# Four slots instead of two for the gathered rows and indices of a graph network's second layer

## The chip, the cores and the metric

One core of one Trainium2 chip runs the whole program. The metric is the device time of one execution in microseconds. An execution is compared with others of the same kernel and with those of the changed kernel on the same chip.

## The reference

Four layers of graph network run one after the other on 6250 nodes with 128 features and 106250 edges sorted by destination (two random directions and the self loops). Each layer normalises the node rows, applies a relu, and sums something over the edges of each destination. The second layer (layer 1 in the code) is the one that changes:

```python
h = jnp.maximum(_layernorm(x, axis=-1), 0.0)
deg = jax.ops.segment_sum(ones, dst, num_segments=N)
dinv = jnp.where(deg > 0, jax.lax.rsqrt(deg), 0.0)
norm = dinv[src] * dinv[dst]
h = x @ W
msg = h[src] * norm[:, None]
agg = jax.ops.segment_sum(msg, dst, num_segments=N)
x = x + jax.nn.relu(agg + b)
```

The third layer sums over the reversed edges (`segment_sum(x_lin[cols] * norm, rows)`), and rows of it are not sorted.

## The kernel before, in words

The edges are cut into 119 groups of 896: seven tiles of 128 edges each (`GROUPS = 119`, `TG = 7`, `LAST = 118`). The order of work on each engine is written out by hand, and semaphores tie the engines together. `over_groups` peels two groups, loops over two groups per turn, and peels the rest. `over_fours` peels four groups, then loops over four per turn (28 turns), then does the last three.

In the edge stage of the second layer two things run side by side for each group c.

- The sum over edges. GpSimd (POOL) issues seven indirect DMAs (`gather_group`, line 652), each of which fetches 128 rows of `table1` at the indices `idx[b]` into one tile of `GA[b]`. TensorE (PE) multiplies the gathered rows by a one-hot matrix of the destinations (`aggregate`, line 1478, 14 matmul records a group) into a window of 64 nodes, and VectorE (DVE) adds that window to `ACC` (`add_window`, line 1049). `idx` and `GA` have two slots. POOL may overwrite slot b with group c once the product of group c-2 is done. DVE writes the indices of group c+1 (`source_indices`, line 1052) once the gather of group c-1 has landed.
- The count matrix for the third layer. DVE builds keys (`keyed`, line 1269) and one-hots (line 1016), PE turns them into counts (`build`, line 1624, 49 matmuls) and into degrees (`count_sources`, line 1632), ScalarE (ACT) copies the counts out of PSUM into `COUNT` (line 862, three copies a group), and the queue of SyncE (SP) works on pairs of groups (`turn_counts`): it waits for the copies, transposes the pair by DMA into `TURN` (line 517, named `HT<-H` in the trace), waits until that has landed, and writes the pair to `edge_counts` in DRAM (line 521). There are 60 pairs, the last of one group. `COUNT` and `TURN` have two slots each. ACT may begin the copies of pair p only when the transpose of pair p-2 has landed:

```python
if i == 0 and a.r % 2 == 0 and a.had(4):
    act.wait_ge(count_turned[slot], 16 * a.u)
```

PE's order is `build(c)`, then the product of group c-1, then `build(c+1)`, and so on. The last pass of `build(c)` waits for the first copy of the group. DVE's order for group c is: degrees of c, indices, keys of c+2, window of c-1, one-hot of c+1.

When the edge stage is over, the dense part of the third layer begins. There SP's queue stores its chunks (`nodes2`, line 529) behind the last write of `edge_counts`.

Of the kernel before, what the change touches and what calls it, by code (L numbers as in the profile page):

```python
# [9 lines left out]
I32 = mybir.dt.int32  # L10
# [12 lines left out]
LANES = 128  # L23
TG = 7
GE = TG * LANES
GROUPS = -(-E // GE)
TILES = GROUPS * TG
LAST = GROUPS - 1
# [72 lines left out]
def gnn_kernel(nc, x, src_g, dst_g, src_rows, dst_rows, edge_attr_128, edge_attr_64_t,  # L101
# [3 lines left out]
    with ctx:  # L105
        def sb(name, shape, dt=F32):
            return ctx.enter_context(nc.sbuf_tensor(name, shape, dt))

        def sem(name):
            return ctx.enter_context(nc.semaphore(name))  # L110

        def dram(name, shape, dt=F32):
            return nc.dram_tensor(name, shape, dt).ap()
# [4 lines left out]
        table1 = dram("table1", (NP, F))  # L118
# [14 lines left out]
        srcI = sb("srcI", [LANES, TILES], I32)  # L133
# [43 lines left out]
        def pair(name, shape, dt=F32):  # L177
            return [sb(f"{name}{b}", shape, dt) for b in range(2)]

        idx = pair("idx", [LANES, TG], I32)  # L180
        GA = pair("GA", [LANES, TG, F])
        POOLED = sb("POOLED", [LANES, 10 * GE])

        def pooled(i):
            return [POOLED[:, (2 * i + b) * GE:(2 * i + b + 1) * GE] for b in range(2)]

        def tiled(i):
            return [p.rearrange("p (g f) -> p g f", f=F) for p in pooled(i)]
        R, ERf = pooled(0), pooled(1)
        ER, A1, A2, A3 = (tiled(i) for i in range(1, 5))  # L190
        DR = [ERf[b][0:W, :].bitcast(I32) for b in range(2)]
        SR = [ERf[b][:, :].bitcast(I32) for b in range(2)]
        L = pair("L", [F, F])
# [44 lines left out]
        def bank(i, rows, cols, at=0):  # L238
            return PS[0:rows, i * 512 + at:i * 512 + at + cols]
# [12 lines left out]
        AGG, AGG1 = bank(6, F, W), bank(5, F, W)  # L252
# [12 lines left out]
        def sems(prefix, names):  # L265
            return {n: sem(f"{prefix}_{n}") for n in names.split()}

        def slot_sems(prefix, n=2):
            return [sem(f"{prefix}{b}") for b in range(n)]
# [16 lines left out]
        e1 = sems("e1", "idx onehot agg added")  # L286
# [6 lines left out]

        gathered, attr_in, rows_in, window_in = (slot_sems(n) for n in ("gathered", "attr_in", "rows_in", "window_in"))
        PASS = ((GROUPS + 1) // 2, GROUPS // 2)
        SLOT_CHUNKS = ((NCH + 1) // 2, NCH // 2)

        x0 = Steps(sem("general0"), rel=1, masks=2, loaded=16 * 3 + 1, masks_t=1, x1=1, g1=1, x2=1, y2=1, g2=1,
                   agg=1, added=1)
# [68 lines left out]
        def edge_cols(buf, c, known=None):  # L368

            if known == LAST:  # L370
                return buf[:, LAST * GE:E], LAST_E
            return buf[:, bass.ds(c * GE, GE)], GE

        def of_group(buf, c):
            return buf[:, bass.ds(c * TG, TG)]

        def over_groups(eng, body):

            last = GROUPS // 2 - 1
            for c in range(2):  # L380
                body(At(c, c, 0, c))
            with eng.Fori(1, last) as t:
                for b in range(2):
                    body(At(2 * t + b, b, t, None))
            for c in range(2 * last, GROUPS):
                body(At(c, c % 2, c // 2, c))

        def over_fours(eng, body):
            def four(u, known):
                for r in range(4):  # L390
                    if known is None or known + r < GROUPS:
                        body(At(4 * u + r, r % 2, 2 * u + r // 2, None if known is None else known + r, u, r))
            four(0, 0)
            with eng.Fori(1, GROUPS // 4) as u:
                four(u, None)
            four(GROUPS // 4, GROUPS // 4 * 4)
# [20 lines left out]
        def part_from_waits(eng):  # L417
            eng.sem_inc(waits_passed, 1)

        def tables_are_stored(eng):  # L420
            for b in range(2):
                eng.wait_ge(tables_stored[b], 32 * SLOT_CHUNKS[b])

# [15 lines left out]
        def _(sp):  # L439
# [24 lines left out]
            def load0(c, b, known, rows_sem, attr_sem):  # L464
                rows, n = edge_cols(dst_rows, c, known)
                sp.dma_start(DR[b][:, 0:n], rows.to_broadcast([W, n])).then_inc(rows_sem, 16)
                attr, n = edge_cols(edge_attr_64_t, c, known)
# [150 lines left out]
        def _(pool):  # L618
# [31 lines left out]
            def gather_group(b, table, done):  # L650
                for g in range(TG):
                    pool.indirect_dma_start(out=GA[b][:, g, :], out_offset=None, in_=table,  # L652
                                            in_offset=bass.IndirectOffsetOnAxis(ap=idx[b][:, g:g + 1], axis=0)
                                            ).then_inc(done, 16)

            def gather(ready, table, read):
                def body(a):
                    pool.wait_ge(ready, a.c + 1)
                    if a.had(2):
                        pool.wait_ge(read, a.c - 1)  # L660
                    part_from_waits(pool)
                    gather_group(a.b, table, gathered[a.b])
                over_groups(pool, body)
# [5 lines left out]
            def gather_general(xs, table):  # L669
                def body(s, c, n, known):  # L670
                    pool.wait_ge(xs.sem, xs.after("masks", n))
                    part_from_waits(pool)
                    gather_group(0, table, general_moved)
                    all_landed(general_moved)
                    pool.sem_inc(xs.sem, 1)
                general_path(pool, body)
# [23 lines left out]


            pool.wait_ge(n1c["stored"], 16 * NCH)
            gather(e1["idx"], table1, e1["agg"])
            gather_general(x1, table1)


# [263 lines left out]
        def _(dve):  # L970
            v = nc.vector
# [79 lines left out]
            def source_indices(ready, c, b):  # L1051
                v.tensor_copy(idx[b][:, :], of_group(srcI, c)).then_inc(ready, 1)  # L1052
# [107 lines left out]
            def one_hot_turned(c, b, t, later):  # L1160
                dve.wait_ge(rows_in[b], 16 * (t + 1))
                if later:
                    dve.wait_ge(e0["x1_win"], c - 1)
                v.tensor_tensor(R[b][0:W, :], DR[b], WIN_NODE[0:W, bass.ds(c, 1)].to_broadcast([W, GE]), ALU.is_equal
                                ).then_inc(e0["onehot_t"], 1)
# [45 lines left out]
            def general0(s, c, n, known):  # L1211
                general_masks(x0, OH[0][:, :, :], s, c, n)
                source_indices(x0.sem, c, 0)
                dve.wait_ge(x0.sem, x0.after("loaded", n))
                v.tensor_scalar(R[0][0:W, :], DR[0], sweep_node[0:W, bass.ds(s, 1)], None, ALU.is_equal
                                ).then_inc(x0.sem, 1)
# [37 lines left out]


            dve.wait_ge(n1c["acc"], NCH)
            for b in range(2):
                source_indices(e1["idx"], b, b)

            def keyed(c, b, later):  # L1260
                if later:
# [21 lines left out]
            def edges1(a):  # L1283
                b, c, other = a.b, a.c, 1 - a.b
                add_degrees(c)
                if a.had(1) and a.has(1):
                    dve.wait_ge(gathered[other], 16 * TG * (PASS[other] + a.t + b))
                    source_indices(e1["idx"], c + 1, other)
                if a.has(2):
                    keyed(c + 2, b, True)  # L1290
                if a.had(1):
                    add_window(e1, c - 1, a.had(2), AGG1)
                    if a.has(1):
                        window_one_hot(e1, OH, c + 1, other, e1["agg"], True)
            over_groups(dve, edges1)
            add_window(e1, GROUPS - 1, True, AGG1)

            def general1(s, c, n, known):
# [95 lines left out]
            def edges3(a):  # L1394
                b, c = a.b, a.c
                window_one_hot(e3, OH, c, b, e3["agg"], a.had(2))
                if a.had(1):
                    add_window(e3, c - 1, a.had(2))
                dve.wait_ge(gathered[b], 16 * TG * (2 * PASS[b] + a.t + 1))
                if a.has(2):  # L1400
                    source_indices(e3["idx"], c + 2, b)
                dve.wait_ge(attr_in[b], 16 * PASS[b] + 32 * (a.t + 1))
                if a.had(2):
                    dve.wait_ge(e3["msg"], c - 1)
                message_in(b).then_inc(e3["msg_in"], 1)
# [32 lines left out]
        def _(pe):  # L1438
# [42 lines left out]
            def group_aggregate(s, c, b, rows, later, agg=AGG):  # L1481
                pe.wait_ge(s["onehot"], c + 1)
                if later:
                    pe.wait_ge(s["added"], c)
                aggregate(rows, b, agg).then_inc(s["agg"], 1)
# [146 lines left out]
                    last = mm(HISTT, HLO[b][:, g, :], HHI[b][:, g, 0:NT], start=g == 0, stop=g == TG - 1)  # L1632
                last.then_inc(hs["done"], 1)

            def aggregate1(c, b, t, later):
                pe.wait_ge(gathered[b], 16 * TG * (PASS[b] + t))
                group_aggregate(e1, c, b, GA[b], later, AGG1)

            def edges1(a):
                build(a.c, a.b, a.had(1))  # L1640
                if a.had(1):
                    aggregate1(a.c - 1, 1 - a.b, a.t + a.b, a.had(2))
            over_groups(pe, edges1)
            aggregate1(LAST, LAST % 2, LAST // 2 + 1, True)

            def general1(s, c, n, known):
                pe.wait_ge(x1.sem, x1.after("loaded", n))
# [173 lines left out]
```

## Time and profile before

| | |
|---|---|
| Time of three runs | 4363.16 us median (4361.04 to 4369.65) |
| Profiled execution: time | 4362.67 us |
| Profiled execution: span | 4360.9 us |
| PE busy | 2809.7 us, 64% of the span |
| POOL busy | 2538.1 us, 58% |
| DVE busy | 1762.3 us, 40% |
| DMA, mean of the span | 144 GB/s |

A busy share is a mean over stages that have different limits. The digits by slice show where a stage begins and ends: each of 40 slices is 109 us, and a digit is the share in tenths.

### The profile page before, as it was taken

Reading aid. Unit: us, or ns where it says so; the run is one execution under the profiler, and the core shown is the slowest. Engines: PE = TensorE matmul, PEld = TensorE weight load, DVE = VectorE, ACT = ScalarE, POOL = GpSimd, SP = SyncE. Lnnn points to the kernel's source line nnn. Section 1 sums busy time; section 2 is a strip of 40 time slices with the busy share of each in tenths; the row PEclk is TensorE's granted clock in tenths of the full one; section 3 lists DMA queues with packets and bytes.
Section 4 is the critical chain, followed back from the end, with each engine's and each line's share of the span. In section 5 each row is a group of like instructions: output and inputs, shape, how many; then the busy total and the mean of one; then the engine's idle time right before and its main releaser. Section 6 shows DMA issues by size and latency. Waiting matters only on the chain.

```text
span 4360.9 us, 64519 instructions
## 1 busy us (share of the span) xinstructions
PE 2809.7 (64%) x19184; PEld 2226.4 (51%) x19184; DVE 1762.3 (40%) x4651; ACT 893.8 (20%) x1063; POOL 2538.1 (58%) x2590
## 2 busy tenths in 40 slices
PE   3688888888766667667667668999953333333334
PEld 2566666666645666666666543444443333333333
DVE  6444444444456666666666550000032222222223
ACT  2222222222234233333333240000031111111111
POOL 2677777777735666766666620000057777777774
PEclk7888888888877777777777769999975555555556
DMA  2444444444327988888898937667423333333333
GB/s 78 122 105 105 111 105 106 105 109 105 97 73 144 208 214 218 223 208 215 221 209 215 212 104 244 224 203 231 149 76 102 101 102 102 106 101 102 101 102 95
DMA packets 713905, 627.24 MB, mean 144 GB/s; under 512 B 437441, under 2 KB 632548, under 8 KB 706050
## 3 DMA queue, kind: packets, MB, share of 16 engines
q1 hardware_dynamic: 598706, 443.78, 38.4%
q0 software_dynamic: 79968, 163.93, 14.9%
q10 hardware_dynamic: 35184, 18.96, 1.5%
q8 instruction: 22, 0.36, 0.0%
q14 instruction: 25, 0.20, 0.0%
HBM read 406.23 MB, written 123.87 MB: 122 GB/s over the span
## 4 chain that ended last, share of the span: by engine, by line
PE 22%; POOL 16%; DMA 14%; issue 11%; DVE 4%; ACT 1%; POOLq 0%; DVEq 0%; ACTq 0%; PEldq 0%
POOL GA L652 16%; DMA GA<-table,idx 13%; PE PS L1715 11%; PE PS L1478 4%; PE PS L1624 4%; DVE POOLED L1392 2%; PE PS L1744 1%; PE PS L1443 1%; PE PS L1463 0%; DVE POOLED L1269 0%; DMA parts<-POOLED 0%; PE PS L1457 0%; PE PS L1444 0%; DVE POOLED L1331 0%; ACT POOLED L888 0%
## 5 line engine op out<-in xcount | busy, mean ns | idle before, releaser
L652 POOL DMA_INDIRECT GA<-table,idx x1666 | 1587.6, 953 | 646.0 <-issue 602.6
L1478 PE MATMUL PS<-OH,POOLED 128*128 128x64 f32 x3332 | 588.8, 350 | 705.4 <-ACT POOLED L952 704.9
L652 POOL DMA_INDIRECT GA<-src_table,idx x833 | 791.6, 950 | 291.2 <-issue 260.8
L1478 PEld LDWEIGHTS PS<-OH,POOLED 128*128 128x128 f32 x3332 | 562.9, 263 | 728.0 <-ACT POOLED L952 712.4
L862 ACT ACTIVATE H<-PS 128x1344 f16<-128x1344 f32 x357 | 362.2, 1040 | 777.6 <-PE PS L1624 776.7
L1624 PE MATMUL PS<-POOLED,HLO 128*128 128x154 f16 (+5 forms) x5831 | 497.5, 255 | 35.8 <-ACT H L862 27.9
L1478 PE MATMUL PS<-OH,GA 128*128 128x64 f32 x1666 | 295.3, 350 | 338.6 <-DMA GA<-table,idx 337.3
L642 POOL TENSOR_TENSOR ln_root<-ln_var,neg_half 128x7 f32<-128x7 f32 x35 | 57.0, 1629 | 749.3 <-DVE ln_var L986 749.1
L1715 PE MATMUL PS<-POOLED 128*128 128x512 f16 (+1 forms) x2340 | 480.0, 369 | 10.5 <-DMA POOLED<-parts 10.5
L1624 PEld LDWEIGHTS PS<-POOLED,HLO 128*128 128x128 f16 x5831 | 461.2, 116 | 46.2 <-ACT H L862 36.2
L1478 PEld LDWEIGHTS PS<-OH,GA 128*128 128x128 f32 x1666 | 280.5, 262 | 352.5 <-issue 330.5
L1715 PEld LDWEIGHTS PS<-POOLED 128*128 128x128 bf16 x2340 | 222.2, 98 | 268.8 <-DMA POOLED<-parts 11.4
L1181 DVE TENSOR_TENSOR POOLED<-PS,r_mb 128x896 f32<-128x896 f32 x119 | 129.9, 1092 | 523.7 <-PE PS L1457 523.7
L1269 DVE TENSOR_TENSOR POOLED<-PS,key 128x300 f16<-128x300 f16 x833 | 340.5, 409 | 0.0
L1052 DVE COPY idx<-srcI 128x7 int32 (+1 forms) x357 | 63.7, 179 | 668.1 <-DMA GA<-table,idx 632.4
L1269 DVE TENSOR_TENSOR POOLED<-PS,key_late 128x288 f16<-128x288 f16 x833 | 332.3, 399 | 0.0
L952 ACT ACTIVATE POOLED<-POOLED 128x896 f32<-128x896 f32 x119 | 113.0, 949 | 973.1 <-DVE POOLED L1392 973.1
L1049 DVE TENSOR_TENSOR ACC<-ACC,PS 128x64 f32 x357 | 78.1, 219 | 550.3 <-PE PS L1478 550.3
L1532 PE MATMUL PS<-ident,GA 128*128 128x128 f32 x833 | 145.4, 326 | 204.5 <-DMA GA<-src_table,idx 204.5
L817 ACT ACTIVATE POOLED<-POOLED 128x896 f32<-128x896 f32 x119 | 113.0, 950 | 549.4 <-DVE POOLED L1181 549.4
L1532 PEld LDWEIGHTS PS<-ident,GA 128*128 128x128 f32 x833 | 108.9, 163 | 220.7 <-DMA GA<-src_table,idx 220.7
L1457 PE MATMUL PS<-w_m,POOLED 128*128 128x128 f32 x1666 | 219.4, 284 | 1.1 <-ACT POOLED L811 1.1
(201 smaller groups left out, 2842.4 us busy)
## 6 DMA issues: line engine op xcount, KB each, us to landing
edge_counts<-HT SPq DMA_DIRECT2D x60, 1568.0 KB
POOLED<-edge_counts SPq DMA_DIRECT2D x60, 896.0 KB, 4.5
POOLED<-edge_counts SPq DMA_DIRECT2D x60, 672.0 KB, 3.9
POOLED<-in_edge_attr SPq DMA_DIRECT2D x119, 256.0 KB
GA<-table,idx POOLq DMA_INDIRECT x1666
POOLED<-in_dst_rows SPq DMA_DIRECT2D x118, 224.0 KB, 3.7
POOLED<-in_edge_attr_t SPq DMA_DIRECT2D x118, 224.0 KB
POOLED<-in_edge_attr SPq DMA_DIRECT2D x118, 192.0 KB
```

Source lines behind the costliest of these rows:

```text
L652: pool.indirect_dma_start(out=GA[b][:, g, :], out_offset=None, in_=table, in_offset=bass.IndirectOffsetOnAxis(ap=idx[b][:, g:g + 1], axis= ...
L817: fn(A3[b][:, :, :], A2[b][:, :, :], ACT.Gelu_apprx_tanh).then_inc(e0["g2"], 1)
L862: fn(COUNT[:, slot, SUB * subs[0]:SUB * (subs[-1] + 1), half:half + W] .rearrange("p (s h) d -> p s h d", h=SUB), built(PASS_BANKS[i][0], ...
L952: fn(A3[b][:, :, :], A2[b][:, :, :], ACT.Silu).then_inc(e3["msg"], 1)
L1181: return v.tensor_tensor(A2[b][:, :, :], tiles(4), r_mb2[:, None, :].to_broadcast([LANES, TG, F]), ALU.add)
L1269: last = v.tensor_tensor(KEYED[b][:, at:at + n].rearrange("p (w two) -> p w two", two=2), IOTA16[:, 0:n].rearrange("p (w two) -> p w two", ...
L1392: return v.tensor_tensor(A2[b][:, :, :], GA[b][:, :, :], ER[b][:, :, :], ALU.add)
L1457: last = mm(tiles(i)[:, j, :], stage[:, j, :], rhs, start=not on_bias, stop=not on_bias or closes(j))
L1478: last = mm(agg, rows[:, g, :], OH[b][:, g, :], start=(g == 0), stop=(g == TG - 1))
L1532: last = mm(tiles(2 * b)[:, g, :], GA[b][:, g, :], ident[:, :], start=False, stop=closes(g), is_transpose=True)
L1624: last = mm(built(at, 1)[:, 0, :, TILE_LOW[g]:TILE_END[g]], HLO[b][:, g, :], moving.rearrange("p (h d) -> p h d", d=d), start=g == 0, stop ...
L1715: done = mm(PS[:, at * 512:at * 512 + n], P2[i][:, part * F:(part + 1) * F], CT[i][:, to:to + n], start=False, stop=False)
```

## The change: what it does

Two more index tiles (`idx_more`) and the two tiles `A3`, which the second layer's edge stage does not use otherwise, make four slots of indices and of gathered rows. Group c uses slot c mod 4. POOL may overwrite a slot with group c once the product of group c-4 is done. DVE writes the indices of groups 0 to 3 ahead, and then those of group c+3 once the gather of group c-1 has landed. POOL, DVE and PE go through the groups with `over_fours` instead of `over_groups`. Each slot has its own semaphore, and the counts that the fourth layer waits for are adapted. The one-hots, the keys, the counts, the transposes and all data are as before.

```diff
+        idx4, GA4 = idx + pair("idx_more", [LANES, TG], I32), GA + A3
...
+        gathered4 = gathered + slot_sems("gathered_more")
+        PASS4 = PASS + (0, 0)
+        FOURS = [(GROUPS - r + 3) // 4 for r in range(4)]
...
-            gather(e1["idx"], table1, e1["agg"])
+            def gather1(a):
+                pool.wait_ge(e1["idx"], a.c + 1)
+                if a.had(4):
+                    pool.wait_ge(e1["agg"], a.c - 3)
+                part_from_waits(pool)
+                for g in range(TG):
+                    pool.indirect_dma_start(out=GA4[a.r][:, g, :], out_offset=None, in_=table1,
+                                            in_offset=bass.IndirectOffsetOnAxis(ap=idx4[a.r][:, g:g + 1], axis=0)
+                                            ).then_inc(gathered4[a.r], 16)
+            over_fours(pool, gather1)
...
-                if a.had(1) and a.has(1):
-                    dve.wait_ge(gathered[other], 16 * TG * (PASS[other] + a.t + b))
-                    source_indices(e1["idx"], c + 1, other)
+                if a.had(1) and a.has(3):
+                    free = (a.r + 3) % 4
+                    dve.wait_ge(gathered4[free], 16 * TG * (PASS4[free] + a.u + (a.r > 0)))
+                    source_indices4(c + 3, free)
...
-            over_groups(dve, edges1)
+            over_fours(dve, edges1)
...
-            def aggregate1(c, b, t, later):
-                pe.wait_ge(gathered[b], 16 * TG * (PASS[b] + t))
-                group_aggregate(e1, c, b, GA[b], later, AGG1)
+            def aggregate1(c, b, r, u, later):
+                pe.wait_ge(gathered4[r], 16 * TG * (PASS4[r] + u))
+                group_aggregate(e1, c, b, GA4[r], later, AGG1)
...
-            over_groups(pe, edges1)
+            over_fours(pe, edges1)
```

## Rows read from the trace of the kernel before

**Rows 1.** The profile's page: DMA by slice, and the chain that ended last.

```profile
DMA  2444444444327988888898937667423333333333
...
PE 22%; POOL 16%; DMA 14%; issue 11%; DVE 4%; ACT 1%; POOLq 0%; DVEq 0%; ACTq 0%; PEldq 0%
```

**Rows 2.** Windows: length, PE, PEld, DVE, ACT, POOL busy, PEclk, DMA share, GB/s.

```profile
1338.00:2480.00 1142.00, 773.94 (x8302) 750.13 (x8302) 753.91 (x2374) 362.21 (x357) 783.02 (x831) 0.77 0.89 212
...
1395.00:1452.00 57.00, 31.93 (x320) 30.73 (x321) 31.15 (x99) 12.49 (x14) 32.34 (x35) 0.73 1.11 207
```

**Rows 3.** Who waited for whom, 1338 to 2480 us (total, times, longest).

```profile
PE PS L1478 <- DMA GA<-table,idx: 328.7, 61, 12.3
...
PEld PS L1624 <- issue: 7.7, 2, 7.4
```

**Rows 4.** Instructions in order of time: GpSimd's gathers (start, us, idle before).

```profile
1337.46 1.06 POOL L652 DMA_INDIRECT GA<-table,idx  x1 [14.69 <-DVE idx L1052]
...
1430.44 0.94 POOL L652 DMA_INDIRECT GA<-table,idx  x1 [6.24 <-issue]
...
1623.24 0.94 POOL L652 DMA_INDIRECT GA<-table,idx  x1 [2.26 <-issue]
...
1630.73 0.94 POOL L652 DMA_INDIRECT GA<-table,idx  x1 [0.30 <-issue]
...
1642.57 0.94 POOL L652 DMA_INDIRECT GA<-table,idx  x1 [2.16 <-issue]
...
2482.04 0.94 POOL L652 DMA_INDIRECT GA<-table,idx  x1 [0.30 <-issue]
```

**Rows 5.** The same view: products on TensorE and the last window add.

```profile
1638.55 3.25 PE L1478 MATMUL PS<-OH,GA 128*128 128x64 f32 x14 [5.96 <-DMA GA<-table,idx]
...
2490.50 0.22 DVE L1049 TENSOR_TENSOR ACC<-ACC,PS 128x64 f32 x1 [5.58 <-PE PS L1478]
```

**Rows 6.** The same view, SyncE's queue: transposes (L517), writes (L521), first store (L529).

```profile
1353.81 8.92 SPq L517 DMA_TRANSPOSE HT<-H  x1
1368.48 0.36 SPq L521 DMA_DIRECT2D edge_counts<-HT  x1
1369.03 13.28 SPq L517 DMA_TRANSPOSE HT<-H  x1
...
1448.01 0.34 SPq L521 DMA_DIRECT2D edge_counts<-HT  x1
1455.49 8.28 SPq L517 DMA_TRANSPOSE HT<-H  x1
...
1868.97 0.34 SPq L521 DMA_DIRECT2D edge_counts<-HT  x1
1874.50 7.63 SPq L517 DMA_TRANSPOSE HT<-H  x1
1886.07 0.33 SPq L521 DMA_DIRECT2D edge_counts<-HT  x1
...
2485.99 0.34 SPq L521 DMA_DIRECT2D edge_counts<-HT  x1
2486.52 10.96 SPq L517 DMA_TRANSPOSE HT<-H  x1
2500.35 0.34 SPq L521 DMA_DIRECT2D edge_counts<-HT  x1
2520.35 0.39 SPq L529 DMA_DIRECT2D table<-table_stage  x1
```

**Rows 7.** What SyncE's queue waited for, 1338 to 2480 us.

```profile
SPq L418 <- ACT H L862: 296.1, 43, 20.4
```

**Rows 8.** Windows of two microseconds in one pair's cycle (columns as in rows 2).

```profile
1632.00:1634.00 2.00, 0.59 (x9) 0.37 (x6) 1.64 (x6) 1.23 (x2) 1.70 (x2) 1.00 1.12 201
1642.00:1644.00 2.00, 2.00 (x19) 2.00 (x17) 2.00 (x6) 0.00 (x0) 1.12 (x2) 0.50 0.96 401
1646.00:1648.00 2.00, 2.00 (x29) 2.00 (x26) 1.11 (x4) 1.71 (x2) 1.39 (x3) 0.96 0.28 72
```

More of the change, by code:

```diff
@@ L1256, in _, with source_indices4 @@
             dve.wait_ge(n1c["acc"], NCH)
-            for b in range(2):
-                source_indices(e1["idx"], b, b)
+            def source_indices4(c, r):
+                v.tensor_copy(idx4[r][:, :], of_group(srcI, c)).then_inc(e1["idx"], 1)
+            for r in range(4):
+                source_indices4(r, r)
             def keyed(c, b, later):
@@ L1398, in edges3 @@
                     add_window(e3, c - 1, a.had(2))
-                dve.wait_ge(gathered[b], 16 * TG * (2 * PASS[b] + a.t + 1))
+                dve.wait_ge(gathered[b], 16 * TG * (PASS[b] + FOURS[b] + a.t + 1))
                 if a.has(2):
@@ L1641, in edges1 @@
                 if a.had(1):
-                    aggregate1(a.c - 1, 1 - a.b, a.t + a.b, a.had(2))
-            over_groups(pe, edges1)
-            aggregate1(LAST, LAST % 2, LAST // 2 + 1, True)
+                    aggregate1(a.c - 1, 1 - a.b, (a.r + 3) % 4, a.u + (a.r > 0), a.had(2))
+            over_fours(pe, edges1)
+            aggregate1(LAST, LAST % 2, LAST % 4, LAST // 4 + 1, True)
             def general1(s, c, n, known):
```

## The prediction

> **What bounds the kernel now.** I read the page first. Its slices show where data moves hardest: from the thirteenth to the twenty-third slice the DMA engines stand at 8 and 9 tenths, and those slices are the edge stage of the second layer. The chain that ended last is spread over PE, POOL and DMA, so no single engine bounds the program [rows 1]. Nothing outside this stage is edited, so the rest of the time is taken as it is.
>
> The table of windows gives the stage, 1142 us: PE 774, DVE 754, ACT 362, POOL 783 busy, DMA share 0.89 [rows 2]. No engine is full by that. But an indirect DMA costs POOL more than its record. Seven gathers of one group start at 1623.24 to 1630.73, so one starts each 1.248 us [rows 4]. 833 of them are 1040 us; the first starts at 1337.46 and the last ends at 2482.98, which is 1145.5 us. So POOL stands still for 106 us of the stage, and this is the most that the change can free.
>
> Where does it stand still? The order of time shows it at every second group. A group that ended its issue at 1631.67 has landed at 1638.55, where PE, idle for 5.96 us, starts its product at 3.25 us; POOL starts the group after next, in the same slot, at 1642.57 [rows 4, 5]. This loop of one slot is 8.43 us of issue, 6.88 of landing, 3.25 of product and 0.77 of hand-over, 19.3 us for two groups, where POOL alone needs 17.5. The waits say the same from PE's side: 328.7 us in 61 waits for gathers [rows 3]. The 55 gaps of 1.1 to 4.1 us in POOL are the slot's (2.16 us here). Seven others, each 112 gathers apart and at the second gather of a group, are not: the first is 6.24 us, the others 2.2 to 4.2 [rows 4]. They stay, some 21 us in all.
>
> Then I read SP's queue, the one worker that the average hides. In steady state it has time: for the stage it waited 296.1 us in 43 waits for ACT's copies [rows 7]. In the first five pairs it had none. Transpose 1 was issued 0.55 us after write 0, and transposes 1 to 4 followed one another like this until the write at 1448.01 [rows 6].
>
> **The change part by part.** *Removed:* the wait for the slot. With four slots a gather needs the product of four groups ago. The landing of 6.88 us and the product of 3.25 lie under three other groups' issue of 8.7 us each, so POOL's own rate is left: 17.5 us a pair, and with the seven gaps 17.8. At that rate POOL would end 106 - 21 = 85 us earlier. DVE writes indices from the same landing (c-1) as before, but for a group that is due 26 us later, so that wait no longer holds anyone.
>
> *Added:* two more index copies ahead of the stage, under 0.3 us each; nothing else per group. The loops are twice as long. PE, DVE and ACT have room: 6.5, 6.3 and 3.0 us of busy time a group by rows 2 over 119 groups, against 8.7.
>
> *What is late next.* If gathers come at 17.8 us a pair, the builds and copies come at that rate too, and SP's queue must follow. What it costs depends on how its two transfers lie.
>
> Apart: transpose 27 was issued 5.53 us after write 26, and its write came 11.57 us later; 17.10 us is the shortest full turn that I found [rows 6]. The two-microsecond windows show why it is cheap: while the write runs the DMA engines move 401 GB/s, in the transpose 201 at a share of 1.12, and between the write's end and the next transpose 72 at 0.28, a lull in which the gathers that have piled up are cleared [rows 8]. The lower bound of a turn is thus POOL's 17.5.
>
> Back to back: the lull is gone. Transposes 1 to 4 took from 1369.03 to 1448.01 with the last hand-over of 0.55 us, 79.5 us for four turns, 19.9 us each [rows 6]. In the middle of that stretch the DMA share was 1.11 at 207 GB/s, against 0.89 at 212 for the stage: more time on packets, no more bytes [rows 2]. The last transpose, issued 0.53 us after a write and with nearly all gathers landed, took 13.83 us [rows 6]. So the pair alone is 14.4 us, and what is above it is the gathers' part: 5.5 us at 19.9, or 0.45 us a gather for 12.2 gathers a turn (35 in 57 us, rows 2). The other end for a back-to-back turn prices each gather by the spaced turn: 17.10 less 14.4 is 2.7 us for 14, so 17.1 at the least; 14 gathers at the measured price give 14.4 + 6.3 = 20.7, the other bound. The early stretch is this very state, so I stay near it. But with four slots the seven gaps of POOL fall on a queue with work in hand, and its own idle time of 2 us a turn thins the gathers. I take 19.8.
>
> Does it get there? Before, the copies of pairs 2, 3 and 4 were done just as the transpose ahead landed, because the slot loop ran at the same 19 to 20 us. After, the first pairs start alike (the first four groups never waited for a slot), so transpose 1 is still issued at 1369. From then on copies come each 17.5 us and turns take 19.8; SP gains no pause, and the lag grows by about 2 us a pair until ACT, two pairs ahead, waits for the transpose of pair p-2. PE waits for ACT's copies, and the products behind them, so POOL is held through four slots at SP's rate. The wait moves from the slot to SP's queue. Before, the first gap of 6.24 us in POOL stopped the products and gave SP's queue its pause of 7 us at 1448; after, with groups in hand, it is all but covered.
>
> The Trainium skill (DMA: Bandwidth & Descriptors, "Issuing engines are not separate DMA queues") says that transfers started by different engines run on the same 16 DMA engines and interleave there. By that rule a faster gatherer takes its time from the transposes; the trace agrees, 11.6 us spaced against 19 to 20 back to back [rows 6]. Without the rule the sum would be the 85 us of POOL alone.
>
> **Sum.** Transpose 58 is issued 57 turns after transpose 1: 1369.0 + 57 x 19.8 = 2497.6. The last group's copies need the transpose of pair 57, landed 0.6 us earlier; then a copy, a short build and two products of 3.25 us end in the last window add, 9.3 us later by my estimate, at 2506.3. Before it ended at 2490.7 [rows 5]. That is +15.6 us. SP's own tail, two turns of 14.4 us without gathers and 5 us to land, ends about 2531; the first store of the third layer, before at 2520.35, comes 15.6 later at 2536, so the tail is covered as it was. The profiled execution took 4362.7 us, 0.5 us below the median of the runs; 4362.7 + 15.6 and that half microsecond give 4379 us. Each microsecond of the turn is 57 us of the result; 19.53 us is the turn at which nothing changes, while today's mean from transpose 0 to 59 is 19.20 [rows 6].
>
> **The rivals.** *POOL becomes the bound* (faster). The turns stay apart, 17.8 us each. For it: the turn of 17.10 us fits under 17.8. Against it: a turn keeps its low price only with a pause of 5.5 us or more before the transpose, and the stage starts without one. Time: 85 us off, 4278 us. It decides if the turn is under about 18.
>
> *Back to back but cheaper* (faster). Gathers held to the slower rate collide less, as in the last transpose of the stage. A turn of 18.9 gives 57 x 18.9 = 1077, less the 1112 that today's end stands for (57 x 19.53 = 1113): 36 us off, 4327 us.
>
> *The wait moves and costs the same.* A turn of 19.4 to 19.7 lies within 0.2% of today's time (8.7 us, about what a measurement of this kernel can tell from no change).
>
> *Code of the longer loops.* PE's turn grows from some 280 to 560 instruction records. If a loop turn had to bring its code in again, each of 28 turns would cost up to the 7.4 us that PE's sequencer once spent in issue [rows 3], 207 us, 4570 us, if nothing covered it. No gap of that kind is in today's loops, and PE has 2 us a group to hide it. The Trainium skill (Runtime: NRT & Kernel Launch, "Instruction fetch mechanics") says that a taken branch whose target has left the window of code held on chip stalls for a fetch; no run here shows the case.
>
> **How the numbers follow.** Back to back at 19.4 to 20.5 (4356 to 4419): 0.53, of which 0.13 is within 0.2%. POOL's bound, around 4278: 0.23. Cheaper turns, 4285 to 4354: 0.17. Code, above 4419: 0.03. The rest, 0.04, is no change for a reason not seen. So slower 0.43, same 0.17, faster 0.40. The forecast is 4379, its own range 4356 to 4419. Since both signs hold much of the chance, the whole range goes down to POOL's bound and cuts both ends: 4274 to 4412.
>
> **What would show it.** In the changed profile the waits of PE for gathers should be nearly gone. If I am right, SP's queue has almost no wait for ACT's copies, writes and transposes follow in 0.6 us, turns are 19 to 20.5 us, the stage's DMA share is at 1.0 or more at no more GB/s, and ACT waits for landed transposes. If SP still waits some 5 us a turn and POOL's gaps are only the seven, POOL's bound was right. The step most likely to be wrong is the price of a back-to-back turn over the whole stage, taken from four turns at its start.

## The result

The changed kernel takes 4326.94 us (median of 4 runs, 4325.74 to 4329.16). The ratio to the kernel before is 0.9914, with a 95% interval of 0.9897 to 0.9932. That is 0.9% faster. The forecast was 4379 us and slightly slower. The time lies inside the stated range, but on the other side of the kernel before, and it is the time of a rival, the back-to-back queue with cheaper turns (4327 us). Here a turn is the time from one transpose's issue to the next, in SyncE's queue.

The profiled execution has a span of 4325.9 us, against 4360.9 before. First the page of the changed kernel: DMA by slice, the chain that ended last, and ACT's copies.

```profile
DMA  2444444444426999999999937667423333333333
...
DMA 28%; PE 14%; POOL 13%; issue 8%; DVE 4%; ACT 1%; SPq 1%; POOLq 0%; DVEq 0%; ACTq 0%; PEldq 0%
DMA HT<-H 24%; POOL GA L656 13%; PE PS L1732 11%; DMA GA<-table,idx 3%; DVE POOLED L1409 2%; PE PS L1761 1%; SPq L525 1%; PE PS L1460 1%; PE PS L1480 0%; DMA parts<-POOLED 0%; PE PS L1461 0%; DVE POOLED L1348 0%; PE PS L1474 0%; ACT POOLED L901 0%; DVE POOLED L1327 0%
...
L875 ACT ACTIVATE H<-PS 128x1344 f16<-128x1344 f32 x357 | 362.4, 1040 | 754.6 <-DMA HT<-H 414.9
```

The page shows three things. DMA stands at nine tenths from the fourteenth slice to the twenty-third, where it was at 8 in most of them [rows 1]. The transpose `HT<-H` now makes up 24% of the chain that ended last, the gathers of `table` only 3%. And ACT now waits for landed transposes. In the kernel before, its idle time ended with PE:

```profile
L862 ACT ACTIVATE H<-PS 128x1344 f16<-128x1344 f32 x357 | 362.2, 1040 | 777.6 <-PE PS L1624 776.7
```

The waits between 1338 and 2445 us say the same, first the engines', then those of SyncE's queue (total, times, longest).

```profile
ACT H L875 <- DMA HT<-H: 404.4, 56, 12.2
...
PE PS L1641 <- ACT H L875: 310.4, 81, 9.3
...
PE PS L1495 <- DMA POOLED<-table,idx_more: 8.3, 2, 5.4
...
PE PS L1495 <- DMA GA<-table,idx: 5.2, 1, 5.2
```

```profile
SPq L422 <- DMA HT<-H: 303.0, 56, 7.4
SPq L422 <- ACT H L875: 21.4, 1, 21.4
```

PE's 328.7 us of waiting for gathers [rows 3] are gone but for three waits, 13.5 us in all (`POOLED` is the trace's name for the two added slots). In their place stand 310 us of waiting for ACT. SyncE's queue waited for ACT once, before the first pair; before it was 296 us in 43 waits [rows 7]. The wait has moved from the slot to the transposes, as forecast.

SyncE's queue in order of time answers to [rows 6]: transposes are line 521, writes 525, the first store of the third layer 533.

```profile
1373.55 16.76 SPq L521 DMA_TRANSPOSE HT<-H  x1
1396.69 0.34 SPq L525 DMA_DIRECT2D edge_counts<-HT  x1
1397.48 12.50 SPq L521 DMA_TRANSPOSE HT<-H  x1
...
1519.85 11.38 SPq L521 DMA_TRANSPOSE HT<-H  x1
...
1594.11 0.33 SPq L525 DMA_DIRECT2D edge_counts<-HT  x1
1595.05 11.42 SPq L521 DMA_TRANSPOSE HT<-H  x1
1609.96 0.34 SPq L525 DMA_DIRECT2D edge_counts<-HT  x1
1610.58 13.18 SPq L521 DMA_TRANSPOSE HT<-H  x1
1630.84 0.33 SPq L525 DMA_DIRECT2D edge_counts<-HT  x1
...
2451.90 10.79 SPq L521 DMA_TRANSPOSE HT<-H  x1
...
2490.99 0.39 SPq L533 DMA_DIRECT2D table<-table_stage  x1
```

From transpose 1 to transpose 58 there are 57 turns in 1078.35 us, 18.92 us each. While POOL still issued without a pause, up to transpose 8, a turn took (1519.85 - 1373.55) / 7 = 20.9 us and held 16.7 gathers; after that, (2451.90 - 1519.85) / 50 = 18.6 us with 13.8 gathers. And single turns differ much: the one from 1595.05 took 15.5 us with 10 gathers, the next 21.2 with 17. One of POOL's pauses, its last gather and the last window add on DVE:

```profile
1600.82 0.94 POOL L713 DMA_INDIRECT GA<-table,idx  x1 [3.39 <-PE PS L1495]
...
2439.23 0.94 POOL L713 DMA_INDIRECT POOLED<-table,idx_more  x1 [0.30 <-issue]
```

```profile
2461.00 0.22 DVE L1062 TENSOR_TENSOR ACC<-ACC,PS 128x64 f32 x1 [3.50 <-PE PS L1495]
```

In the short turn POOL stood still for 3.39 us, from 2.4 to 5.8 us after the transpose was issued. This overlaps with the write of the pair before: from 1597 to 1599 us the DMA engines moved 389 GB/s, from 1599 to 1601 they moved 190 (columns as in [rows 2]):

```profile
1597.00:1599.00 2.00, 2.00 (x12) 2.00 (x11) 1.74 (x6) 0.92 (x1) 0.43 (x1) 0.50 1.15 389
1599.00:1601.00 2.00, 2.00 (x17) 2.00 (x17) 2.00 (x8) 0.00 (x0) 0.18 (x1) 0.50 0.88 190
```

In the long turn POOL never paused. The pattern holds beyond these two. Of the 49 turns from transpose 9 on, 24 have more than 1 us of pause in their first 6 us; they took 17.6 us on average with 12.4 gathers, the other 25 took 19.8 us with 15.2. Number and time of the gathers change together here, so these turns alone do not tell which of the two counts.

The last add ended at 2461.22, against 2490.72 before [rows 5]: 29.5 us of the span's 35 us are the stage. The first store of the third layer came 29.4 us earlier. The other 5.6 us lie behind it, in work that is the same in both programs; runs of the kernel before alone spread by more than that, so they are not put down to the change.

### The profile page after: what moved, and what is told of

Read it like the earlier page. It is cut to its first block, busy times and chain, and to the rows that moved or that the text cites. A ratio compares the mean times of both kernels' runs of the same rounds, so it can differ in the third digit from the quotient of the medians.

```text
span 4325.9 us, 64289 instructions
## 1 busy us (share of the span) xinstructions
PE 2816.6 (65%) x19184; PEld 2242.2 (52%) x19184; DVE 1756.5 (41%) x4651; ACT 894.1 (21%) x1063; POOL 2535.1 (59%) x2590
## 3 DMA queue, kind: packets, MB, share of 16 engines
q10 hardware_dynamic: 35184, 18.96, 1.5%
## 4 chain that ended last, share of the span: by engine, by line
DMA 28%; PE 14%; POOL 13%; issue 8%; DVE 4%; ACT 1%; SPq 1%; POOLq 0%; DVEq 0%; ACTq 0%; PEldq 0%
DMA HT<-H 24%; POOL GA L656 13%; PE PS L1732 11%; DMA GA<-table,idx 3%; DVE POOLED L1409 2%; PE PS L1761 1%; SPq L525 1%; PE PS L1460 1%; PE PS L1480 0%; DMA parts<-POOLED 0%; PE PS L1461 0%; DVE POOLED L1348 0%; PE PS L1474 0%; ACT POOLED L901 0%; DVE POOLED L1327 0%
## 5 line engine op out<-in xcount | busy, mean ns | idle before, releaser
L1495 PE MATMUL PS<-OH,POOLED 128*128 128x64 f32 x4158 | 726.9, 347 | 709.7 <-ACT POOLED L965 699.9
L1495 PEld LDWEIGHTS PS<-OH,POOLED 128*128 128x128 f32 x4158 | 697.0, 260 | 733.1 <-ACT POOLED L965 707.4
L656 POOL DMA_INDIRECT GA<-table,idx x833 | 798.3, 958 | 269.9 <-issue 266.1
L1641 PE MATMUL PS<-POOLED,HLO 128*128 128x154 f16 (+5 forms) x5831 | 524.5, 262 | 326.1 <-ACT H L875 318.6
L1641 PEld LDWEIGHTS PS<-POOLED,HLO 128*128 128x128 f16 x5831 | 482.5, 119 | 336.4 <-ACT H L875 326.7
L875 ACT ACTIVATE H<-PS 128x1344 f16<-128x1344 f32 x357 | 362.4, 1040 | 754.6 <-DMA HT<-H 414.9
L713 POOL DMA_INDIRECT GA<-table,idx x420 | 396.4, 944 | 183.3 <-issue 120.7
L713 POOL DMA_INDIRECT POOLED<-table,idx_more x413 | 389.7, 944 | 146.2 <-issue 138.2
L1023 DVE TENSOR_TENSOR OH<-PS,dst_rel 128x448 f32<-128x448 f32 x357 | 219.8, 616 | 0.6
```

What stands on the lines that cost most here:

```text
L713: pool.indirect_dma_start(out=GA4[a.r][:, g, :], out_offset=None, in_=table1, in_offset=bass.IndirectOffsetOnAxis(ap=idx4[a.r][:, g:g + 1] ...
L875: fn(COUNT[:, slot, SUB * subs[0]:SUB * (subs[-1] + 1), half:half + W] .rearrange("p (s h) d -> p s h d", h=SUB), built(PASS_BANKS[i][0], ...
L1023: return v.tensor_tensor(to, IOTA[:, None, 0:width].to_broadcast([LANES, TG, width]), values[:, :, None].to_broadcast([LANES, TG, width]), ...
L1495: last = mm(agg, rows[:, g, :], OH[b][:, g, :], start=(g == 0), stop=(g == TG - 1))
L1641: last = mm(built(at, 1)[:, 0, :, TILE_LOW[g]:TILE_END[g]], HLO[b][:, g, :], moving.rearrange("p (h d) -> p h d", d=d), start=g == 0, stop ...
```

## The experiments

Each was run beside the kernel before; ratios are to it, with a 95% interval. A time without a ratio is that of a single execution; thirteen executions of the kernel before spread over 14 us, so a difference of that size is not read from one. "Turn" is the mean over the 57 turns from transpose 1 to 58. Unless said otherwise, the base is the changed kernel.

**Depth two.** Four slots and loops of four, but POOL waits as before.

```diff
-                if a.had(4):
-                    pool.wait_ge(e1["agg"], a.c - 3)
+                if a.had(2):
+                    pool.wait_ge(e1["agg"], a.c - 1)
```

> The changed kernel, but POOL waits for the product of two groups ago instead of four: four slots and the loops of four are kept, the depth of two is back. Theory (the depth is what frees time, and the loops and slots cost nothing): back to the time of the kernel before, 4363 us, with SyncE's queue waiting for ACT some 5 us a turn. Rival (the longer loops or the two slots in POOLED bring a part): near 4345 or lower; if the longer loops cost something that the depth hides, above 4370.

4355.97 us, ratio 0.9986 (0.9976 to 0.9995). The turn is 19.36 us, before it was 19.34, and SyncE's queue waits for ACT's copies 317.6 us in 51 waits between 1338 and 2400 us. So the depth makes the gain. Longer loops and slots that lie in `POOLED` cost nothing that can be seen.

**Depth three** (`a.had(3)`, `a.c - 2`).

> The changed kernel with POOL waiting for the product of three groups ago. Theory (SyncE's queue is the bound after the change, and the third slot already takes the slot's wait away): 4327 us within 0.2%. Rival (each slot buys some time, the fourth too): 4340 to 4350.

4320.54 us, ratio 0.9909 (0.9893 to 0.9926), turn 18.96. The third slot does all of it. The fourth buys nothing, since the bound is then another one.

**Spaced transfers.**

```diff
                 sp.dma_start(edge_counts[...], TURN[...]).then_inc(count_stored[slot], 16)
+                sp.wait_ge(count_stored[slot], 16 * a.u + 16)
+                part_from_waits(sp)
```

> The changed kernel, but SyncE's queue also waits until a write of the counts has landed before it issues the next transpose, so that transfers lie apart as before the change. Theory A (back to back is dear because the gathers pile up behind the write and the lull is gone; apart, a turn costs 17.1 to 17.8): 4260 to 4290 us. Theory B (what makes a transpose slow is that gathers are in flight while it runs, and a pause costs what it costs): turns of 19 to 20 us, 4330 to 4390.

4284.86 us, ratio 0.9828 (0.9812 to 0.9845): the added wait doubles the gain. Its queue (writes and transposes as above):

```profile
1599.61 7.92 SPq L521 DMA_TRANSPOSE HT<-H  x1
1612.00 0.33 SPq L525 DMA_DIRECT2D edge_counts<-HT  x1
1618.53 7.80 SPq L521 DMA_TRANSPOSE HT<-H  x1
1629.82 0.34 SPq L525 DMA_DIRECT2D edge_counts<-HT  x1
1635.86 7.76 SPq L521 DMA_TRANSPOSE HT<-H  x1
```

A turn is now 6.2 us of pause and 12.0 us from transpose to write, 18.21 in all, less than 18.92 without a pause. The time lies in the range of theory A, but the turn is above its 17.1 to 17.8. The queue still does not wait for ACT after the first pair. Over 1500 to 2100 us the windows read (columns as in [rows 2]), first the changed kernel, then the spaced one:

```profile
1500.00:2100.00 600.00, 420.80 (x4493) 415.19 (x4490) 403.03 (x1281) 195.40 (x194) 423.66 (x450) 0.76 1.10 221
```

```profile
1500.00:2100.00 600.00, 437.94 (x4620) 432.76 (x4620) 418.44 (x1326) 201.42 (x199) 443.90 (x472) 0.76 0.94 229
```

A lower DMA share, 0.94 for 1.10, moves more bytes, 229 GB/s for 221. The share adds up the times of packets, so above 1 these times overlap; I read the excess as waiting, since no more bytes come of it.

**No gathers**, back to back and spaced. `range(TG)` in `gather1` becomes `range(0)`, and the waits on gathers go. The products take what lies in the slots.

> The changed kernel with all gathers of the second layer left out (the products take what lies in the slots). Both theories: turns of SyncE's queue of 14.4 us as in the last one of the stage, or less if that one was still slowed, so the stage ends 57 x 4.5 = 257 us earlier, near 4070 us, unless PE and DVE take over at 13 us a pair. It gives the turn's own price, which the price of a gather is counted from.

> No gathers in the second layer, and SyncE's queue waits for a write to land before the next transpose. Theory (spacing saves nothing by itself; it saves because gathers that piled up behind the write are cleared in the lull): the turn is longer than the 13.46 us back to back, about 14.5 to 15.5, so that a gather costs 0.2 to 0.27 us in a spaced turn of 18.2 and 0.39 in a back-to-back one. Rival (back-to-back transfers hinder each other even without gathers): 13.5 us or less.

4007.61 and 4099.01 us. One turn of each, back to back first:

```profile
1593.77 10.57 SPq L521 DMA_TRANSPOSE HT<-H  x1
1606.22 0.34 SPq L525 DMA_DIRECT2D edge_counts<-HT  x1
1606.84 10.87 SPq L521 DMA_TRANSPOSE HT<-H  x1
```

```profile
1598.70 7.40 SPq L521 DMA_TRANSPOSE HT<-H  x1
1608.19 0.34 SPq L525 DMA_DIRECT2D edge_counts<-HT  x1
1613.68 7.34 SPq L521 DMA_TRANSPOSE HT<-H  x1
```

The mean turns are 13.46 and 15.19 us. So the pair alone costs 13.46, not the 14.4 of the last turn that the forecast used, and the first time is 62 us below the 4070 expected. The pause by itself loses 1.7 us. What it saves it saves on the gathers: (18.92 - 13.46) / 14 = 0.39 us a gather back to back, (18.21 - 15.19) / 14 = 0.22 spaced.

**Four of seven gathers**, back to back and spaced (tiles 4 to 6 of a slot keep what lies in them).

> The changed kernel with four of a group's seven gathers (the tiles 4 to 6 of a slot keep what lies in them). A back-to-back turn cost 13.46 us with no gather and 18.92 with 14. Theory A (a price per gather): 8 gathers give 13.46 + 8 x 0.39 = 16.6 us. Theory B (a transpose is slow for as long as gathers are in flight beside it, whatever their number): the turn stays above 17.5 if they are spread over it, since POOL issues 8 gathers in 10 us of it.

> Four of seven gathers a group, and the spaced queue. From the runs so far a turn is 13.46 us + 0.39 a gather back to back, and 15.19 + 0.216 a gather spaced; the lines cross at 10 gathers a pair. Theory: with 8 gathers the spaced turn is 16.9 us against 16.42 back to back, so spacing loses about 28 us here (4200 against 4171). Rival (spacing is better at any load): 4140 to 4165.

4171.15 us at a turn of 16.42, and 4221.68 us at 17.19. By the mean price the first should be 16.6, which it nearly is; theory B's 17.5 fell. The spaced turn is the longer one, as expected, by 0.8 us instead of 0.5. Of the three loads tried, spacing pays with 14 gathers a pair; with none or 8 it loses.

**No transposes** after the first two; the writes stay.

> The changed kernel with only the first two transposes of the counts; the queue still writes a pair to memory each time, and ACT does not wait for transposes. It prices POOL as the bound. Theory: POOL's gathers run from 1339 to about 2400 with gaps in few places, the stage ends near 2410, and the time is 4270 to 4290 us, like the spaced kernel. Rival (the write alone holds the gathers up): above 4300.

4247.22 us. POOL's first and last gather:

```profile
1334.98 1.06 POOL L716 DMA_INDIRECT GA<-table,idx  x1 [13.62 <-DVE idx_more L1274]
...
2373.79 0.94 POOL L716 DMA_INDIRECT POOLED<-table,idx_more  x1 [0.30 <-issue]
```

833 gathers in 1039.75 us without one gap. This is POOL's bound, 80 us below the changed kernel and 23 us below the 4270 expected at the least. The seven gaps that the forecast kept as fixed are gone too. They do not hang on the transposes alone: the changed kernel has six such gaps of 1.9 us, now 98 gathers apart, and with depth three there are none although all transposes run.

**Writes on ScalarE's queue.** ACT issues the write of pair p-2 at its wait for the transpose of p-2; SyncE's queue issues transposes without waiting for them to land, and writes only the last two pairs itself. In the second run it waits again before it goes on.

```diff
                 sp.dma_start_transpose(TURN[...], COUNT[...]).then_inc(count_turned[slot], 16)
+                if a.known is None or a.known < 2 * (PAIRS - 2):
+                    return
                 sp.wait_ge(count_turned[slot], 16 * a.u + 16)
...
                     if i == 0 and a.r % 2 == 0 and a.had(4):
                         act.wait_ge(count_turned[slot], 16 * a.u)
+                        act.dma_start(edge_counts[...], TURN[...]).then_inc(count_stored[slot], 16)
```

> The changed kernel, but ScalarE issues the write of pair p-2 on its own queue when it begins the copies of pair p, so that SyncE's queue issues transposes only. Theory (the bound is the chain of latencies in one queue: landing, issue, start of the write): a turn falls to 17.5 to 18 us and POOL becomes the bound, 4270 to 4300. Rival (the bound is DMA time, gathers beside transposes): turns stay at 18.5 to 19.5, 4320 to 4350.

> ScalarE issues the writes on its own queue as in the run of 4562 us, but SyncE's queue waits again for each transpose to land before it issues the next, so that no two transposes are queued. Theory (the write's large packets and the transpose's small ones alternate on the same DMA engines and hold each other up): turns of 21 us or more, 4450 or more. Rival (two transposes in the queue were what cost): 18 to 19 us, 4290 to 4340.

4562.27 us, ratio 1.0485 (1.0457 to 1.0513), and 4330.02 us. The theory fell in both. In the first run the rival fell too: neither had foreseen a slower kernel. In the second the rival held (18 to 19 us, 4290 to 4340). From the writes' issues the turns are 23.0 and 19.0 us. Which queue issues the write makes no difference that a single execution can show; two transposes in the queue at once cost 4 us a pair.

**The kernel before, spaced.**

> The kernel before with the spaced queue. Theory (there the slot's wait bounds, and the transfers already lie apart but for the first turns): within 0.3% of before, perhaps 3 to 8 us less from the first turns; spacing is worth its 1.0% only with the slots. Rival (spacing helps by itself): 4320 or less.

4345.71 us, ratio 0.9983 (0.9971 to 0.9994). Alone, spacing mends little but the first turns, 18.64 for 20.51 us in the first seven: 13.1 of the 13.6 us by which its 57 turns are shorter.

**Spaced, depth three.**

> The spaced kernel with POOL waiting for the product of three groups ago. Theory (three slots cover landing and product; SyncE's turn of 18.2 us is the bound): 4285 within 0.2%. Rival (the fourth slot matters when the turns are shorter): 4290 to 4310.

4282.57 us, ratio 0.9840 (0.9826 to 0.9853), turn 18.30. Three slots are enough here too. This and the spaced kernel of four slots are the fastest that compute everything.

**When the gathers are issued.** POOL holds the gathers of pair p until the write of pair p-2 has landed, or only until its transpose has; first with 8 gathers a pair, then the former with all 14.

```diff
                 part_from_waits(pool)
+                if a.r % 2 == 0 and a.had(4):
+                    pool.wait_ge(count_stored[a.r // 2], 16 * a.u)    # or count_turned
+                    part_from_waits(pool)
```

> Four of seven gathers a group back to back, and POOL holds the gathers of pair p until the write of pair p-2 has landed, so that the 8 gathers of a turn (10 us of issue) start when the write is over. Theory (what makes a gather dear is that it piles up behind the write and then meets the transpose): the turn falls from 16.42 towards 13.46 + 8 x 0.216 = 15.2 us. Rival (only the number counts): 16.4.

> The same, but POOL holds the gathers of pair p only until the transpose of pair p-2 has landed, so that the 8 gathers start together with the write, three of them beside it. Theory: the turn is 16.4 to 17.5 us, one us or more above the run that starts them after the write. Rival (only the number counts): the same turn as there.

> The changed kernel with all gathers, held until the write of pair p-2 has landed. POOL issues for 17.5 us of a turn, so a hold can keep it off the write for the rest of the turn only. Theory: the turn stays at 18.5 to 19 us, 4310 to 4330, and spacing the transposes (4285) is the better cure. Rival (holding works at full load too): 4290 or less.

The two with 8 gathers, SyncE's queue of the one that starts them after the write, then of the one that starts them with it:

```profile
1696.39 10.80 SPq L521 DMA_TRANSPOSE HT<-H  x1
1711.43 0.34 SPq L525 DMA_DIRECT2D edge_counts<-HT  x1
1712.05 10.95 SPq L521 DMA_TRANSPOSE HT<-H  x1
```

```profile
1690.19 12.51 SPq L521 DMA_TRANSPOSE HT<-H  x1
1708.89 0.34 SPq L525 DMA_DIRECT2D edge_counts<-HT  x1
1709.52 12.65 SPq L521 DMA_TRANSPOSE HT<-H  x1
```

The gathers of one turn begin in the first at 1702.21, 5.8 us after the transpose's issue, and in the second at 1709.41, with the next transpose:

```profile
1702.21 0.94 POOL L716 DMA_INDIRECT POOLED<-table,idx_more  x1 [5.29 <-DMA edge_counts<-HT]
```

```profile
1709.41 0.94 POOL L716 DMA_INDIRECT GA<-table,idx  x1 [9.95 <-DMA HT<-H]
```

In both, the queue runs back to back: 0.9 and 0.8 us from a write to the next transpose, so late copies are not what makes the difference. The start of the gathers alone makes turns of 15.66 and 18.92 us, and 4140.85 and 4322.73 us. The direction was expected, but the second is 1.4 us above the longest turn forecast for it. Eight gathers issued at the wrong time cost as much as fourteen in the changed kernel. The write lands 5.8 us after the next transpose was issued in the first run, so early gathers meet both transfers, and the two runs do not tell which of them they disturb.

At full load the hold gives 4311.15 us, ratio 0.9890 (0.9873 to 0.9906), turn 18.49. POOL issues for 17.5 us of a turn and cannot keep off the write. Its turns alternate, most of them between 12.5 and 15.5 us and between 21 and 24, and the queue waits for ACT's copies again (138 us in 34 waits from 1338 to 2400 us), so this mean is not the price of one state.

## Why the prediction was wrong, step by step

*The slot is what holds POOL, and four slots take the wait away.* Right. Depth two brings the old time back, and PE's waits for gathers vanish. The loops and the index copies cost nothing, and the rival of the code's length did not come.

*The wait moves to SyncE's queue, which then runs back to back for the whole stage.* Right, with most of the marks that the forecast named: gaps of 0.5 to 1.0 us at every turn, one wait for ACT, a DMA share of 1.1, ACT waiting for transposes. Two were missed: the turns are not within 19 to 20.5 us, and the bytes did rise a little, to 221 GB/s from 1500 to 2100 us where the kernel before has 216.

The Trainium skill's rule that the forecast named (DMA: Bandwidth & Descriptors, "Issuing engines are not separate DMA queues") points the same way, and the runs agree: 14 gathers issued by POOL stretch a turn of SyncE's queue from 13.46 to 18.92 us. The forecast's own support for it was weaker. It set 11.6 us beside 19 to 20 us, but the first is the way from a transpose to its write and the others are whole turns; whole turns are 17.1 and 19.9 us [rows 6]. A small slip besides: the thirteenth slice of DMA stands at 7, not at 8 or 9 [rows 1].

*A back-to-back turn costs 19.8 us.* This is the step that failed. It measured 18.92. The ledger closes with it: the forecast had the last window add at 2506.3; 57 turns of 0.88 us less are 50.2, transpose 1 was issued 4.5 us later than before (1373.55 for 1369.03), which gives 2460.6; measured was 2461.2. The estimate of the way from transpose 58 to the last add held (8.7 us, measured 9.3), and so did the hiding of the tail.

*Why the price was too high.* The forecast took four turns at the start of the kernel before, 19.9 us each, for the state of the whole stage. In its terms, 5.5 us of them were the part of 12.2 gathers, 0.45 us a gather, above 14.4 us for the pair alone. Three things were wrong with that.

- The pair alone is 13.46 us. This does not lower the forecast by its own rule: the same four turns then give (19.9 - 13.46) / 12.2 = 0.53 us a gather, and 14 gathers give 20.9 us instead of 20.7. That 19.8 less 14.4 comes near the measured 18.92 less 13.46 is a coincidence.
- The four turns hold 51 gathers, 12.8 a turn; the window from 1395 to 1452 us, which gave 12.2, leaves out the first of them. This too is small.
- A gather has no single price. With the same 8 in a turn it is (15.66 - 13.46) / 8 = 0.28 us when they start after the write, and (18.92 - 13.46) / 8 = 0.68 when they start with it. With 14 it is 0.39 over the changed kernel's stage, and the four turns had 0.50.

Fewer gathers in a longer turn (12.8 in 19.9 us, against 13.8 in 18.6 after transpose 8 of the changed kernel) cannot come from their number. What differs in the order of time is where POOL pauses. In the four turns the pauses came late: transpose 2 was issued at 1389.94, and POOL paused up to 1403.56, 11 to 14 us later, long after the write. Once SyncE's queue holds the changed kernel back, POOL's pauses end 5.8 to 6.0 us after a transpose's issue in most turns that have one, so they lie beside the write, as in the turn from 1595.05. That the placement decides the price is shown by the two holds with 8 gathers; that it is the whole difference between 19.9 and 18.9 is argued from the order of time and was not tried alone.

*The rival that came true.* "Back to back but cheaper" had the turn right (18.9). Its 4327 us are met to 0.1 us partly by luck: it counted 36 us for the stage, which gave 29.5, and 5.6 us lie behind the stage, where nothing was forecast. Its reason, that gathers held to a slower rate collide less, was not tried by itself; with the same number of gathers, their start made the difference.

*Spaced turns cost 17.1 to 17.8.* A little low: 18.21 with 14 gathers in the run that spaces every turn. The shortest of many turns is not their mean.

*POOL's bound, 85 us off, 4278.* Too small: without transposes the time is 4247 us, 116 below the kernel before (108 below the executions beside it). The sum of 1040 us for 833 gathers was right (1039.75), so with the transposes out of the way all 106 us of POOL's idle time could be had. The forecast had kept 21 of them for the seven gaps, and that run has none.

*The choice.* The turn at which nothing changes is 19.53 us, and the forecast stood 0.3 us above it, on a price known to 1 us either way. The direction rested on that alone.

What stays open: why gathers that start with the write make the transpose after it slow, why two queued transposes hinder each other, and what sets POOL's gaps every 112 or 98 gathers. The runs show when, not how.

## What to carry to other kernels

When a slot's wait is taken away, find the queue that is next and price its turn in the state it will then be in, with the load that it will then carry and at the times at which it will carry it; a few turns at the start are a thin sample when the break-even lies within their spread. A transfer queue that never waits is not at its best: with 14 gathers a pair, a wait that kept the write and the next transpose apart made the kernel 0.9% faster than the change alone. Where a third slot already covers landing and use, a fourth is only memory.

## What the runs showed of the hardware that was not expected

- A DMA share above 1 is no sign of more work: 1.10 moved 221 GB/s, 0.94 moved 229.
- With the same transfers, moving the start of 8 gathers of 64 KB by some 6 us changed a turn from 15.66 to 18.92 us.
- A wait for the write in SyncE's queue shortened the turn from 18.92 to 18.21 us with 14 gathers (a pause of 6.2 us), and lengthened it from 13.46 to 15.19 us with none (5.7 us).
- Two transposes queued at once took 23.0 us a pair, one at a time 19.0.
- Every 112 gathers POOL stood still for 2 to 6 us in the kernel before, every 98 for 1.9 us in the changed kernel, and in this way not once with depth three or without transposes.
